# A delta-rule attention block on eight cores: new order of four engines' lists, single output products between chain steps, x loaded from the start

## What was changed

`build_constants`: x is loaded there, right behind the FFN weight and ahead of the tables; ScalarE waits for the weight alone; `neg_a` and the scaled biases are made behind the transposed weight. `first_ffn` waits on these loads' semaphores, which get a `clear` of their own behind it. The output weights come in four strided loads of 1 MB: tile 0's columns of yT when slot 60 is projected, tile 1's a slot later, the other two at slot 64. 60 products (15 heads times 4 strips) are spread over 19 places of TensorE's list in slots 64 to 67, into four banks; the last head's 4 follow at the end (`last_products`), and `add_out` adds them. `second_ffn` has only the FFN left, and its weight is loaded into M["raw"] by SP at slot 65.

```diff
             def _(sp):
-                sp.dma_start(w[:, :, :], d["ffn_w"].rearrange("(t p) n -> p t n", p=P)).then_inc(S["loaded"], 16)
+                sp.dma_start(w[:, :, :], d["ffn_w"].rearrange("(t p) n -> p t n", p=P)).then_inc(S["w_loaded"], 16)
+                for part in range(sh.tiles):
+                    sp.dma_start(tabs["x_parts"][part], d["x"][part * TT:(part + 1) * TT, :].rearrange("(s p) n -> p s n", p=P))\
+                      .then_inc(tabs["x_loaded"][part], 16)
                 for dst, src in tabs["loads"]:
...
-                act.wait_ge(S["loaded"], loads)
+                act.wait_ge(S["w_loaded"], 16)
                 for t in range(sh.kt):
                     act.activation(sgn[:, t, :], w[:, t, :], ACT.Abs,
                                    accum_out=alpha[:, t:t + 1]).then_inc(S["alpha_ready"], 1)
+                act.wait_ge(S["loaded"], loads)
                 act.activation(tabs["neg_a"][:, :], tabs["a_log"][:, :], ACT.Exp).then_inc(S["alpha_ready"], 1)
...
+                for t in range(sh.kt):
+                    dve.wait_ge(S["turned"], t + 1)
+                    dve.tensor_copy(bwT[:, t, :], ps[t % 2][:, 0:sh.width]).then_inc(S["copied"], 1)
+                dve.wait_ge(S["alpha_ready"], sh.kt + 1)
                 then(dve.tensor_scalar(tabs["neg_a"][:, :], tabs["neg_a"][:, :], -1.0, None, ALU.mult))
                 then(dve.tensor_scalar(tabs["half_bg"][:, :], tabs["half_bg"][:, :], 0.5, None, ALU.mult))
                 then(dve.tensor_scalar(tabs["half_norm"][:, :], tabs["half_norm"][:, :], 0.5, None, ALU.mult))
                 then(dve.tensor_scalar(half_bias[:, :], half_bias[:, :], 0.5, None, ALU.mult))
-                for t in range(sh.kt):
-                    dve.wait_ge(S["turned"], t + 1)
-                    dve.tensor_copy(bwT[:, t, :], ps[t % 2][:, 0:sh.width]).then_inc(S["copied"], 1)
...
+OUT_SHARE = (10, 20, 16, 14)
+OUT_HEADS = (0, 4, 8, 12, 1, 5, 9, 13, 2, 6, 10, 3, 7, 11, 14)
+WO_PART = (0, 1, 2, 2)
+OUT_BANKS = ("o", "sums", "low", "high")
+LAST_BANKS = ("bt", "sums", "low", "o")
...
             def load_out_weights(j):
-                if j == work:
+                for part, after in enumerate((work - NT, work - NT + 1, work - 1)):
+                    if j != after + 1:
+                        continue
                     for x in range(3):
-                        need(sp, proj[x], proj[x].upto(j - 1))
-                    sp.dma_start(M["wo"][:, :, :], d["wo"].rearrange("p (h n) -> p h n", n=sh.width)).then_inc(Sm["wo_loaded"], 16)
+                        need(sp, proj[x], proj[x].upto(after))
+                    need(sp, q_carry, q_carry.upto(after))
+                    for i in range(NT):
+                        if WO_PART[i] == part:
+                            sp.dma_start(M["wo"].rearrange("p (t i) n -> p t i n", i=NT)[:, :, i, :],
+                                         d["wo"].rearrange("p (t i n) -> p t i n", i=NT, n=sh.width)[:, :, i, :])\
...
-            def out_products(j, piece):
...
+            def out_products(j, n):
+
+                if not work <= j < work + len(OUT_SHARE):
+                    return
+                first, count = sum(OUT_SHARE[:j - work]), OUT_SHARE[j - work]
+                for k in range(first + count * n // 19, first + count * (n + 1) // 19):
+                    s, at = k // len(OUT_HEADS), k % len(OUT_HEADS)
+                    h = OUT_HEADS[at]
+                    if at == 0:
+                        if s == 0:
+                            need(pe, o_out, o_out.upto(work - 1))
+                        if s == 1:
+                            need(pe, amp, amp.upto(work))
+                            need(pe, blogit, blogit.upto(work))
+                        if s >= 2:
+                            need(pe, picked, picked.upto(work + 1))
+                            need(pe, picked5, picked5.upto(work + 1))
+                            need(pe, picked6, picked6.upto(work + 1))
+                            need(pe, picked_q, picked_q.upto(work + 1))
+                    if s == 0:
+                        pe.wait_ge(Sm[f"wo_loaded{WO_PART[h % NT]}"], 32 if WO_PART[h % NT] == 2 else 16)
+                    if h == sh.heads - 2:
+                        need(pe, o_gated, sh.heads - 1)
+                    mm = pe.matmul(PS[OUT_BANKS[s]][:, 0:sh.width], M["o_all"][:, h, s * P:(s + 1) * P], M["wo"][:, h, :],
+                                   start=(at == 0), stop=(at == len(OUT_HEADS) - 1))
+                    if at == len(OUT_HEADS) - 1:
+                        mm.then_inc(Sm["out_part"], 1)
+
+            def last_products(j):
+
+                if j != slots - 1:
+                    return
+                need(pe, o_gated, sh.heads)
+                need(pe, n6_out, n6_out.upto(j))
+                need(pe, o_out, o_out.upto(j))
+                for s in range(NU):
+                    if s in (1, 2):
+                        need(pe, out_added, s + 1)
+                    pe.matmul(PS[LAST_BANKS[s]][:, 0:sh.width], M["o_all"][:, sh.heads - 1, s * P:(s + 1) * P], M["wo"][:, sh.heads - 1, :],
+                              start=True, stop=True).then_inc(Sm["out_part"], 1)
 
...
```

The lists, TensorE's (indentation cut):

```diff
-level_x(j - 1, 2)
+turn_features(j - 1)
+write_state(j - 1, 0)
+out_products(j - 1, 0)
 project_q_carry(j)
-products(j - 1, 0)
-write_state(j - 1, 0)
+hidden(j - 1)
+correct(j - 1, 2)
+out_products(j - 1, 1)
 project(j - 1, XK, (3,))
-turn_features(j - 1)
-correct(j - 1, 2)
 products(j - 1, 1)
-hidden(j - 1)
+level_x(j - 1, 3)
+out_products(j - 1, 2)
+gate_rows(j - 1)
 read_state(j - 1, 1)
-level_x(j - 1, 3)
+out_products(j - 1, 3)
+second_layer(j - 1)
+correct(j - 1, 3)
+out_products(j - 1, 4)
 turn_v(j - 1)
-second_layer(j - 1)
+spread(j - 1, "bc_a", 1, amp, bc_a)
+solve(j - 1, 1)
+out_products(j - 1, 5)
 products(j - 1, 2)
-solve(j - 1, 1)
-spread(j - 1, "bc_a", 1, amp, bc_a)
+level_x(j - 1, 4)
+out_products(j - 1, 6)
 write_state(j - 1, 1)
-correct(j - 1, 3)
+out_products(j - 1, 7)
+correct(j - 1, 4)
+out_products(j - 1, 8)
+project(j, XV, (0,))
+project(j, XV, (1,))
+read_state(j - 1, 2)
+out_products(j - 1, 9)
+level_x5(j - 1)
+out_products(j - 1, 10)
 products(j - 1, 3)
-project(j, XV, (0,))
-level_x(j - 1, 4)
-project(j, XV, (1,))
-correct(j - 1, 4)
-read_state(j - 1, 2)
+solve(j - 1, 2)
+out_products(j - 1, 11)
 project(j, XV, (2,))
+correct5(j - 1)
+out_products(j - 1, 12)
+predict(j - 1)
+write_state(j - 1, 2)
+out_products(j - 1, 13)
 project(j, XV, (3,))
-solve(j - 1, 2)
-level_x5(j - 1)
 products(j - 1, 4)
-correct5(j - 1)
-write_state(j - 1, 2)
-predict(j - 1)
 read_state(j - 1, 3)
+out_products(j - 1, 14)
+token_sums(j - 1)
 level_x6(j - 1)
+out_products(j - 1, 15)
 solve(j - 1, 3)
+out_products(j - 1, 16)
+spread(j - 1, "bc_c", 0, coef, bc_c)
+project(j, XQ, (0,))
+correct6(j - 1)
+out_products(j - 1, 17)
+project(j, XQ, (1,))
+write_state(j - 1, 3)
+out_products(j - 1, 18)
+project(j, XQ, (2,))
 products(j - 1, 5)
-write_state(j - 1, 3)
-correct6(j - 1)
-spread(j - 1, "bc_c", 0, coef, bc_c)
+project(j, XQ, (3,))
 turn_k(j - 1)
+level_x(j, 1)
 read_state(j, 0)
-token_sums(j - 1)
-level_x(j, 1)
+project(j, XK, (0,))
 products(j - 1, 6)
 correct(j, 1)
-project(j, XQ, (0,))
-project(j, XQ, (1,))
-project(j, XQ, (2,))
-project(j, XQ, (3,))
-project(j, XK, (0,))
 project(j, XK, (1,))
 project(j, XK, (2,))
 turn_o(j - 1)
-gate_rows(j)
+products(j, 0)
 solve(j, 0)
-out_products(j - 1, 0)
-out_products(j - 1, 1)
-out_products(j - 1, 2)
-out_products(j - 1, 3)
-out_products(j - 1, 4)
-out_products(j - 1, 5)
-out_products(j - 1, 6)
+level_x(j, 2)
+last_products(j - 1)
```

ScalarE's:

```diff
-take_features(j - 1)
 take_raw(j - 1, XK)
-hidden_silu(j - 1)
+take_x(j - 1, 3)
+silu_of(j - 1, XV)
 take_q_carry(j)
 gate_tanh(j - 1)
-silu_of(j - 1, XQ)
-take_x(j - 1, 3)
-square_q(j - 1)
+take_w(j - 1, 1)
+take_x(j - 1, 4)
 take_v(j - 1)
-take_w(j - 1, 1)
+silu_of(j - 1, XK)
 exp_log_tables(j - 1)
 beta_exp(j - 1)
+square_values(j - 1)
 soft_abs(j - 1)
-soft_exp(j - 1)
-take_x(j - 1, 4)
-soft_log(j - 1)
-square_values(j - 1)
-silu_of(j - 1, XK)
 take_x5(j - 1)
 take_w(j - 1, 2)
+square_q(j - 1)
+soft_exp(j - 1)
 square_k(j - 1)
+take_inverse5(j - 1)
+soft_log(j - 1)
+take_turned5(j - 1)
 soft_relu(j - 1)
-take_inverse5(j - 1)
-take_turned5(j - 1)
 take_raw(j, XV)
+square_predictions(j - 1)
 take_x6(j - 1)
+decays(j - 1)
 take_w(j - 1, 3)
-square_predictions(j - 1)
+error_magnitudes(j - 1)
 take_inverse6(j - 1)
-exp_log_tables(j - 1)
-decays(j - 1)
+square_errors(j - 1)
+take_raw(j, XQ)
 take_x(j, 1)
-error_magnitudes(j - 1)
-normed(j - 1)
-o_squares(j - 1)
-square_errors(j - 1)
-take_k(j - 1)
 square_roots(j - 1)
 take_level6(j - 1)
-take_raw(j, XQ)
 take_level5(j - 1)
+finish_root(j - 1)
+o_squares(j - 1)
+take_k(j - 1)
+normed(j - 1)
 take_w(j, 0)
 take_x(j, 2)
-finish_root(j)
-silu_of(j, XV)
+take_features(j)
+silu_of(j, XQ)
+hidden_silu(j)
```

VectorE's:

```diff
-scale_up(j - 1, 0)
-new_state(j - 1, 0)
-conv_tap(j - 1, XQ, 2)
-invert(j - 1, 2)
```

(80 more changed lines are left out.)

113 lines of the change are left out of this document (44 added, 69 removed).

## The computation

```python
x = x + 0.5 * ffn(layernorm(x))            # ffn: x @ bw.T + bias, bw = sign(w) * mean|w|
y = layernorm(x)
q, k, v = silu(conv4(y @ Wq.T)), silu(conv4(y @ Wk.T)), silu(conv4(y @ Wv.T))
# beta, amp: a small MLP over three statistics of (k @ Wsv.T, v)
g = -exp(A_log) * softplus(k / |k| * amp + dt_bias)
for t in range(2048):                      # one state S (128 x 128) per head
    S = S * exp(g[t]); delta = (v[t] - kn[t] @ S) * beta[t]
    S = S + outer(kn[t], delta); o[t] = (qn[t] * 128**-0.5) @ S
x = x + (rmsnorm(o) * norm_w * sigmoid(y @ Wg1.T @ Wg2.T + bg2)) @ Wo.T
x = x + 0.5 * ffn(layernorm(x))
```

## Where the time went without the edit

| | us |
|---|---|
| runs of the kernel before | 2279.3, 2318.4 (median 2298.9) |
| the profiled execution | 2287.1 |
| its span on core 5, the slowest (the others 2263.8 to 2277.6) | 2284.7 |
| first `decays` to last (64 slots) | 173.1 to 2129.6 |
| mean granted TensorE clock of the eight cores | 0.888 to 0.906 |

### One profiled run, no edit

One profiled execution on the slowest core, in us unless ns is written; L12 is line 12 of the kernel. 1 busy time (PEld: TensorE's weight loads), 2 busy tenths in 40 slices (PEclk: granted clock), 3 DMA queues, 4 the chain that ended last, 5 costly groups with the idle time before them and its releaser, 6 DMA issues. The chain is left out here.

```text
span 2284.7 us, 100516 instructions; the slowest of 8 cores (2263.8 to 2284.7 us)
## 1 busy us (share of the span) xinstructions
PE 2052.2 (90%) x40520; PEld 1400.1 (61%) x40520; DVE 1818.0 (80%) x5571; ACT 1686.8 (74%) x4999; POOL 656.1 (29%) x1155
## 2 busy tenths in 40 slices
...
DMA packets 15891, 33.90 MB, mean 15 GB/s; under 512 B 2620, under 2 KB 5448, under 8 KB 15048
## 3 DMA queue, kind: packets, MB, share of 16 engines
...
## 5 line engine op out<-in xcount | busy, mean ns | idle before, releaser
L800 PE MATMUL h_ps_wide<-yT,wqkv 128*128 128x512 f32 x1152 | 635.4, 676 | 5.9 <-PEq L86 4.1
L733 POOL TENSOR_TENSOR h_del<-h_u,h_del 128x512 f32<-128x512 f32 x64 | 109.0, 1703 | 1106.1 <-DVE h_del L1610 1106.1
L800 PEld LDWEIGHTS h_ps_wide<-yT,wqkv 128*128 128x128 f32 x1152 | 218.2, 212 | 171.1 <-issue 164.2
L1658 DVE TENSOR_SCALAR h_keys<-h_keys 128x512 f32<-128x512 f32 (+2 forms) x640 | 274.4, 451 | 11.6
L1692 DVE TENSOR_TENSOR h_keys<-h_keys,h_decay_up 128x512 f32<-128x512 f32 x384 | 259.3, 675 | 7.3 <-PE h_ps_high L924 1.8
L924 PE MATMUL h_ps_low<-h_keys 128*32 128x16 f32 (+1 forms) x6656 | 156.0, 198 | 26.2 <-ACT h_lower L1318 16.4
L950 PEld LDWEIGHTS h_ps_bt<-h_N,xl 32*32 32x32 f32 x8192 | 97.1, 114 | 117.9 <-issue 58.3
L1500 DVE SCALAR_TENSOR_TENSOR h_v<-raw,conv_tab,h_v 128x512 f32<-128x512 f32 x192 | 161.0, 838 | 8.6 <-ACT h_v L1183 8.5
L1260 ACT ACT_TABLE_LOAD x128 | 164.2, 1283 | 2.3
L1500 DVE SCALAR_TENSOR_TENSOR h_keys<-raw,conv_tab,h_keys 128x512 f32<-128x512 f32 x192 | 163.4, 851 | 2.0 <-ACT h_keys L1183 1.8
L1190 ACT ACT_TABLE_LOAD x127 | 162.9, 1283 | 2.3
...
## 6 DMA issues: line engine op xcount, KB each, us to landing
...
```

What stands on the lines that cost most here:

```text
L800: mm = pe.matmul(out[:, :], M["wqkv"][:, n % 2, x, t * P:(t + 1) * P], M["yT"][:, t, i * TT:(i + 1) * TT], start=(t == 0), stop=(t == sh.k ...
L1658: dve.tensor_scalar(x, x, GRID, GRID, ALU.add, ALU.subtract).then_inc(Sm[signal], 1)
```

## On the chip

The kernel now needs 5.6% less time.

The changed kernel takes 2161.3 us (median of 12 runs, 2143.4 to 2240.7) beside 2287.9 for the kernel before (10 runs, 2275.5 to 2318.4). The ratio is 0.944, interval 0.939 to 0.948: 5.6% faster. The forecast was 2169. In some executions of either kernel the cores of one die are granted a lower clock and take longer; the medians and ranges hold these too, the ratios leave them out.

The account below looks back on a forecast made before the run. The prediction took the bound as mixed: VectorE in one slot of four, engine-to-engine chains in three. 2287.1 - 83 - 5 - 4 - 26 = 2169 us, forecast 2110 to 2215, whole range 2085 to 2262.

Parts of the forecast that it names:

- The steady slots: The 63 slots: a head takes 117.5 us for 122.9, 5.4 less, times 15.3 heads: -83 us.
- Three waits lose their cause: Steady slots: waits for take_o, o_squares and the query's raw copy go, 105.9 us over 16 heads, 6.6 a head.
- ScalarE isn't the limit: Steady slots: 128 fewer table loads, 164 us of ScalarE's time, count only through what was queued behind them.
- The walk through the new lists: Steady slots: new lists laid against each other with timeline distances give a head of 114.2 us at full clock.
- VectorE's slot: The slot whose scores stage is the own tile, VectorE busy 30.8 of 32.6 us before; forecast 31.2 us.
- a period near 117.5 in undisturbed heads: Steady slots: a sign that would show the prediction right, 117.5 us a head where 122.9 was measured before.
- The VectorE rival: Steady slots: VectorE becomes the bound, order nearly perfect, 112.5 us a head, -159 for -83, so 2093 us; chance 0.16.
- The clock rival: Slots: denser matmuls lower the granted clock, 11.4 us more a head in half of the heads, 2260 us; chance 0.10.
- The decay chain: Slots: decays ahead of take_w(3) waits for GpSimd's late chain; 2361 us if late by 3 us; chance 0.06.
- The head of the program: Program start: x loaded early, first statistics at 36.5 us (-5.8), a second barrier costs about 0.9: -5 us.
- The load of the output weights: One 4 MB load becomes four of 1 MB, removing a TensorE stall of 3.58 us and what it delays: -4 us.
- The output projection: Last slots and end: single products fill 18.5 us of idle time, clock gives 9, end gives 2: -26 us.

Follow-up runs that it names:

- changed, short taps: Changed kernel with the convolution taps of keys and values on half of the columns, to shorten VectorE's list: 2116.1 us.
- three waits in the old lists: Kernel before with only the waits for take_o, o_squares and the query's raw copy taken away by moving steps: ratio 0.988.
- both parts in the old lists: Kernel before with those three waits moved away and three table loads a slot for five (the keys' silu a copy): 2325.2 us.
- three loads in the old lists: Kernel before with three ScalarE table loads a slot for five, the keys' silu a copy and the second exp/log load left out: ratio 0.994.

## Afterwards

### Why the prediction was right, and where it wasn't

**The total** was 2169 for 2161.3, and its parts -83, -5, -4, -26. Measured between the slowest cores: -86.3 in the slots, -5.4 at the head, -21.0 in the tail. In means over the cores: -106.1, -9.1, -21.1. The first comparison flatters; by the second the slots' term was 23 us too small, and in the profiled execution the cores' spread took 23.6 back. Without the old profile's stretches at 0.81 it was still some 14 us too small. That the total comes within 8 us of the forecast is in part luck.

**The steady slots: the size held, the reason failed.** The step that failed is "Three waits lose their cause ... 6.6 us a head", from which I took 5.4. Those waits alone are worth 13.6 us in the slots (0.9 us a head; 0.2 in heads without a stretch at 0.81) or 27 by the ratio of the times, not 83; with the loads taken away as well they are worth nothing. A group of waits says where a circle closes; its sum isn't what its removal gives. What is left is the whole order: TensorE isn't busy in 4.6 us of a head for 8.8 (mean length less busy time of 96 heads, 12 on each of 8 cores; before, of the 84 without a stretch at 0.81), and the head's time at 1.2 GHz fell from 18.9 to 10.8 us. I tried to part these two by a straight line through these heads of each kernel, length against time at 1.2 GHz. It puts a head without any at 119.1 us before and 113.0 after, and gives 0.22 us before and 0.39 after for each us at 1.2 GHz, which makes 4.2 us a head in either kernel. By this estimate the 6.0 us between 123.2 and 117.2 are all the order itself. For the kernel before it is an extrapolation (no head had less than 6.8 us), and no run here makes a better one. Which moves of the new order give them isn't shown either: the order stands as the cause because the parts tried, alone and together, don't give the gain.

**"ScalarE isn't the limit"** held for the changed kernel as it stands (one load less: nothing) and for the old one (164 us less: 7). As a reason to leave the loads out of the sum it failed: with five loads the new order takes 1.036 and, at the other place, 1.026 of the old kernel's time. Without the two loads gone the new order gives nothing.

**The walk through the new lists** gave 31.2 + 28 + 27.5 + 27.5 = 114.2 us at full clock; the rows show 29.8, 28.1, 27.5 and 27.1, 112.5. "VectorE's slot" was over-sized: 31.2 for 28.1. The largest slot is another, with TensorE busy for all of its 29.8 us. The 3.3 us added for the clock were 4.7 in the mean over the cores (117.2 a head) and 6.2 on the slowest (1870.2/15.75 = 118.7). So 117.5 is right for the mean head. As the sign that the prediction named, a period near 117.5 in undisturbed heads, it missed: these take 112.5.

**The VectorE rival** gave 112.5 us a head, which is what an undisturbed head takes. But its reason doesn't hold: 5.9 us less of VectorE's work shortens that head by 1.2. At full clock no engine alone bounds it: 5.4 us less on ScalarE gives 0.1, 5.9 on VectorE 1.2, and a slot of the kernel with fewer projection products, one of the few there at full clock, took 28.3 us for 28.1 with TensorE busy 22.5 us for 26.1. What is left, as I read it, is a circle of steps over all three; which steps, no run shows.

**The clock rival had the wrong sign.** It had a denser kernel at a lower clock; the denser kernel got 0.940 for 0.895, and the one with fewer products 0.812. The Trainium skill, "TensorE: Matmul & The Clock Gate", Part 1, says that the throttled state is the default and that activity releases it; by that rule more waits mean a lower clock. Between the far ends the traces agree, in between they don't (us a head, means over up to 96 heads, without those that have a stretch at 0.81):

| kernel | TensorE not busy | at 1.2 GHz | length |
|---|---|---|---|
| changed, short taps | 4.0 | 6.0 | 114.0 |
| changed | 4.6 | 10.8 | 117.2 |
| three waits in the old lists | 7.3 | 20.3 | 123.0 |
| both parts in the old lists | 7.6 | 21.5 | 123.4 |
| before | 8.8 | 18.9 | 123.2 |
| three loads in the old lists | 9.7 | 18.2 | 123.4 |
| changed, fewer projection products | 14.9 | 48.6 | 127.3 |

In the old lists the sum of the idle time doesn't order the kernels. For the last row the straight line gives 113.4 us for a head without time at the lower clock, beside 113.0 for the changed kernel. By this estimate (no head of it had less than 30.7 us) all that it loses is the clock.

The prediction cites a limit to 13/16 from the same part of the Trainium skill, which takes the whole die. By their size the stretches at 0.81 fit it. But they come on two cores of a die at a time (on all four only once, in the profile of both parts together), and the denser order doesn't bring more of them: six cores before, none and two in the changed kernel's profiles. The head at 0.73 from which the rival had its price holds much of them: core 5 has 128 us at 0.81 between 816 and 975 us.

**The decay chain** isn't slow in the changed kernel. The rival's mechanism is real, though, and needed two loads more to show (85.5 us of waits for GpSimd, and 38 us less where the loads stand behind the chain).

**The head of the program**: first statistics at 36.5 forecast, 32.6 measured. I had the loads end near 30 us with 1.3 us of VectorE and a store and barrier of 5.4 us behind (which add up to 36.7, not 36.5); the store is issued at 29.69 and the barrier is through at 32.58, 2.9 us. In the slowest cores' difference it is -5.4 all the same, since the first `decays` of those two cores lie apart for other reasons too; in the mean it is -9.1.

**The load of the output weights**, -4: the stall isn't gone. It stands behind the last two loads (issued at 1988.89 us, and 1 MB of FFN weight at 1993.70):

```profile
1999.16 0.62 PE L939 MATMUL h_ps_high<-h_keys 128*32 128x16 f32 x29 [2.77 <-issue]
```

2.77 us for 3.58. Over the eight cores the longest such wait there is 1.2 to 3.8 us, mean 1.9, where it was 2.3 to 5.0, mean 3.7. Two cores have another, of 1.5 and 1.8 us, behind the first load, none behind the second. So about 1.4 us of stall are gone in the mean. The term was too large.

**The output projection**, -26: measured -21, from two parts that both missed. Single products against blocks are worth more than the 27 (18.5 + 9) that I gave them, 35 us of the tail or 30 to 34 of the span. But with blocks the new lists need 168.1 us for the tail, 14 more than the old ones' 154.1 for the same 64 products, where my sum had about 2. In the tail TensorE is at 1.2 GHz for 66 us before, 84 with blocks in the new lists and 32 in the changed kernel, means over the cores. What makes the new lists slower there, beside the clock, stays open.
